# A loop over 16 images, written out on the five engines of a transformer-block kernel

## The diff under test

On TensorE, ScalarE, VectorE, GpSimd and the DMA-issuing engine the hardware loop becomes a Python loop: the same instructions are written once for each image, the jump and the loop's register are gone, and the values of all waits and the addresses of the transfers are constants.

```diff
-            with sp.Fori(1, IMGS - 2) as it:
+            for it in range(1, IMGS - 2):
                 image(LOOP, it)
             image(LOOP, IMGS - 2, ahead=False)
             image(LAST, IMGS - 1)
...
-            with pool.Fori(1, IMGS - 1) as it:
+            for it in range(1, IMGS - 1):
                 image(LOOP, it)
...
-            with pe.Fori(1, IMGS - 1) as it:
+            for it in range(1, IMGS - 1):
                 image(LOOP, it)
...
-            with sc.Fori(1, IMGS - 1) as it:
+            for it in range(1, IMGS - 1):
                 image(LOOP, it)
...
-            with ve.Fori(1, IMGS - 1) as it:
+            for it in range(1, IMGS - 1):
                 image(LOOP, it)
```

## What the kernel has to compute

```python
def L0(x, ...):                     # x_flat: (16, 1024, 256)
    q, k, v = split(layer_norm(x_flat, g1, beta1) @ w_qkv.T)       # 8 heads of 32
    out = softmax(q @ k.T * 32 ** -0.5) @ v
    y = x_flat + out @ w_proj.T + b_proj
    return y + relu(layer_norm(y, g2, beta2) @ w1.T + b1) @ w2.T + b2

def L1(x, ...):                     # x: (16, 256, 1024)
    f, g, h = wf @ x + bf, wg @ x + bg, wh @ x + bh                # 32 channels each
    x0 = h @ softmax(f.T @ g).T
    return (wv @ x0 + bv) * gamma + x
```

## Where the time went without the edit

| | us |
|---|---|
| median of three runs | 4489.83 (4487.15 to 4490.51) |
| the profiled execution, its own time | 4492.61 |
| its span in the trace | 4490.8 |
| TensorE matmuls, busy | 4111.7 (92%) |
| VectorE, busy | 2581.8 (57%) |
| ScalarE, busy | 2033.3 (45%) |
| GpSimd, busy | 414.1 (9%) |

### Its profile

One profiled execution on the slowest core, in us unless ns is written; L12 is line 12 of the kernel. 1 busy time (PEld: TensorE's weight loads), 2 busy tenths in 40 slices (PEclk: granted clock), 3 DMA queues, 4 the chain that ended last, 5 costly groups with the idle time before them and its releaser, 6 DMA issues.

```text
span 4490.8 us, 57873 instructions
## 1 busy us (share of the span) xinstructions
PE 4111.7 (92%) x19892; PEld 2121.1 (47%) x19892; DVE 2581.8 (57%) x3698; ACT 2033.3 (45%) x2321; POOL 414.1 (9%) x330
## 2 busy tenths in 40 slices
PE   4999999989999898998989999899998989989997
PEld 3345363544535445463454635446354453634534
DVE  3765655656466564756646556564665646566544
ACT  1254545445454453544535444454544535445453
POOL 2100101001010100101001010010101001010000
PEclk8799999989999898998989999899998989989898
DMA  2111101111110111101111011111101111011100
GB/s 82 33 29 40 46 20 47 23 52 33 41 46 20 39 29 41 45 20 39 29 41 46 20 42 26 48 38 41 46 20 39 29 41 45 20 39 29 31 17 10
DMA packets 55306, 159.73 MB, mean 36 GB/s; under 512 B 14800, under 2 KB 17584, under 8 KB 54960
## 3 DMA queue, kind: packets, MB, share of 16 engines
q1 hardware_dynamic: 54960, 155.26, 13.1%
HBM read 36.91 MB, written 16.78 MB: 12 GB/s over the span
## 4 chain that ended last, share of the span: by engine, by line
issue 43%; PE 39%; DVE 7%; POOL 5%; ACT 4%; DMA 1%; SPq 0%; POOLq 0%; ACTq 0%; DVEq 0%
PE lin L535 8%; PE maxp L584 8%; PE lin L617 5%; PE lin L636 4%; PE lin L659 4%; PE lin L640 4%; PE lin L759 3%; DVE mx L1092 3%; POOL sq L456 1%; ACT pr L851 1%; POOL xc L473 1%; POOL sq L450 1%; DMA qs<-negm 1%; PE maxp L596 1%; PE lin L733 1%
## 5 line engine op out<-in xcount | busy, mean ns | idle before, releaser
L1092 DVE TENSOR_REDUCE mx<-maxp 128x1 f32<-128x512 f32 x2304 | 1544.4, 687 | 1000.3 <-PE maxp L584 982.1
L851 ACT ACTIVATE pr<-lin 128x1024 f32<-128x1024 f32 x1152 | 1144.1, 1022 | 1266.9 <-PE lin L617 1266.4
L584 PE MATMUL maxp<-ks,qs 96*128 96x512 f32 x2304 | 1083.0, 488 | 109.7 <-issue 27.2
L584 PEld LDWEIGHTS maxp<-ks,qs 96*128 96x128 f32 x2304 | 452.6, 201 | 1067.8 <-DVE mx L1092 886.8
L617 PE MATMUL lin<-qs,ks 97*128 97x512 f32 x2304 | 806.6, 440 | 88.9 <-DMA qs<-negm 47.1
L617 PEld LDWEIGHTS lin<-qs,ks 97*128 97x128 f32 x2304 | 446.9, 202 | 372.3 <-issue 221.6
L636 PE MATMUL lin<-pr,vals 128*32 128x512 f32 x4096 | 559.1, 618 | 1.6 <-ACT pr L851 1.2
L640 PE MATMUL lin<-pr,ones 128*32 128x512 f32 x4096 | 546.0, 605 | 0.0
L535 PE MATMUL lin<-act,w_s 128*128 128x512 f32 x1536 | 374.5, 398 | 20.2 <-DVE act L1164 20.2
L659 PE MATMUL lin<-ks,w_s 128*128 128x512 f32 x1024 | 333.6, 407 | 0.0
L535 PEld LDWEIGHTS lin<-act,w_s 128*128 128x128 f32 x1536 | 287.9, 189 | 93.8 <-issue 25.2
(11 more groups left out here) (119 smaller groups left out, 3311.8 us busy)
## 6 DMA issues: line engine op xcount, KB each, us to landing
qs<-xc SPq DMA_DIRECT2D x192, 128.0 KB, 2.4
ks<-y SPq DMA_DIRECT2D x192, 128.0 KB, 2.4
qs<-act SPq DMA_DIRECT2D x192, 128.0 KB, 2.4
ks<-act SPq DMA_DIRECT2D x192, 128.0 KB, 2.4
xc<-in_x SPq DMA_DIRECT2D x16, 1024.0 KB, 4.9
xin<-in_x SPq DMA_DIRECT2D x16, 1024.0 KB, 6.9
out_y<-y SPq DMA_DIRECT2D x32, 512.0 KB, 2.7
xc<-in_w SPq DMA_DIRECT2D x2, 512.0 KB, 4.6
```

Source lines behind the costliest of these rows:

```text
L584: last = pe.matmul(bank, q[:, t * P:t * P + P], k[:, columns(n)], start=True, stop=True)
L851: nc.scalar.activation(pr[:, idx % 4, :, :], lin[:, idx % 2, :, :], ACT.Exp, scale=scale).then_inc(exp_done, 1)
L1092: V.tensor_reduce(mx[:, n, item:item + 1], bank, AX.X, ALU.max).then_inc(ring_read, 1)
```

## On the chip

New time over old: 0.9847, so faster.

The kernel takes 4422.44 us (median of four runs, 4417.35 to 4423.74) where the kernel before takes 4490.17 us in the same series: 67.7 us less, a ratio of 0.9847 with a 95% interval of 0.983 to 0.9864. In a second series of five runs it took 4414.56 us beside 4487.74 us, 73.2 us less (0.9838, 0.9823 to 0.9854). The forecast was 4400 us, with a range of 4372 to 4430. The profiled execution of the kernel after took 4417.35 us, with a span of 4415.6 us; that of before had 4490.8 us, so the two traces differ by 75.2 us. That is more than the medians do, since the traced run of after is the fastest of its four.

What follows compares the result with a forecast made beforehand. The prediction took TensorE, busy 92% of the span, to set the pace alone; removing its jumps, 6.81 us each, 13 times, saves 88.5 us from the kernel before, giving 4400 us, range 4372 to 4430.

Steps and rivals of the forecast that it cites:

- TensorE alone sets the pace at the boundary: At the image boundary, the other engines wait for TensorE's first scores and maxima; TensorE is busy for 92% of the span.
- Nothing counted for the register arithmetic before the waits: Before TensorE's waits in each loop image: removing this arithmetic was counted as no gain, at most a small extra.
- The rival, that straight programs arrive too slowly: In written-out images of five engines: nine code stalls per image, about 345 us, giving 4746 us; chance of slower 0.04.
- The sum, 88.5 us: Total saving at TensorE's jumps: 2.74 us before and 4.07 us after the first scores, 6.81 us, 13 times.
- the first stall: TensorE idle before a new image's first scores after a jump back: 2.74 us, charged 13 times.
- the second stall: TensorE idle before a new image's first maxima after a jump: 1.90 us, within the 4.07 us charged per jump.
- the matmul term: Slower matmuls after a jump, within the 4.07 us charged after the first scores; 43.9 us over 13 jumps.

Runs made afterwards that it cites:

- run 77: The loop written out on TensorE alone, the other four engines keeping theirs, against the kernel before: 4409.27 us beside 4485.97 us, 76.7 us less.

## Afterwards

### Why the prediction was right, and which term was too large

**The main cause.** At the end of each pass TensorE jumps back to the head of its loop, and the code there arrives only after the jump has begun (the jump begins 3.69 to 4.14 us before the first scores, the first packet 2.67 to 3.14 us before them, the second 0.25 to 0.82 us after them): TensorE stands still for about 2.9 us before the first scores of the next image and for about 2.1 us before its first maxima, 13 times each, 65.4 us in all. Written out, no such wait is left, and the kernel takes 67.7 us less (4490.17 to 4422.44). With the loop and all its register waits kept, and one instruction added that announces the jump on TensorE, the kernel fell from 4485.97 to 4406.34 us, 79.6 us. Both waits were gone, and the jump's own record fell from 3.32 us or more to 0.39 us or less. That one run shows both that the late code is the cost and that a jump without a packet of code in the 14 us ahead of the first scores leaves no idle time there.

**TensorE alone sets the pace at the boundary: right.** With the loop written out on TensorE alone the kernel took 4409.27 us beside 4485.97 us; with it written out on the four other engines alone, 4485.22 us. The other engines jump back too, but they wait for TensorE's scores anyway: at the first boundary ScalarE stood idle for 4.70 us before its first exponential.

**Nothing counted for the register arithmetic before the waits: right.** With TensorE's images written out but its waits still on a register, the kernel took 4407.52 us, no more than with constants. The forecast had taken the first stall off a loop image and was left with 269.20 - 2.74 = 266.5 us (it says 266.4) for an image with its arithmetic but without its jump; the median image of the kernel after, without either, is 266.1 us.

**The rival, that straight programs arrive too slowly, at nine stalls per image: did not happen.** No wait of TensorE ends by "issue" in the kernel after, though about ten packets of its code come in each image, 158 in all where the loop took 200. The nine stalls per image were the author's assumption; the written-out images have none.

**The sum, 88.5 us: too large by 15 to 21.** Measured were 67.7 us in one series and 73.2 us in another. The forecast charged each of 13 jumps with 2.74 us of idle time before the first scores and with 4.07 us after them. The 4.07 us are the difference between image 1, entered without a jump, and image 2, entered by one. How they divide is in the trace of before (window, length, TensorE busy, granted clock), with one wait of image 1:

```profile
423.58:692.78 269.20, 251.09 (x1243) 0.96 0.14 36
692.78:966.05 273.27, 254.47 (x1240) 0.94 0.14 36
...
427.51 0.50 PE L584 MATMUL maxp<-ks,qs 96*128 96x512 f32 x1 [1.68 <-DVE mx L1092]
```

Only 0.69 us of the 4.07 are idle time, since image 1 has a wait of 1.68 us for VectorE where image 2 has the second stall of 1.90 us and 0.60 us of that wait. The other 3.38 us are matmuls at a lower clock. Over 13 jumps the sum was thus 44.6 us of idle time and 43.9 us of matmuls. The traces gave 52.4 and 22.8 us. The term that was too large is the matmuls at the low clock:

- The forecast let every image run as image 1 did once its stall was taken off, at 266.5 us: 14 images would be 3730.4 us, and in the kernel after they took 3740.7.
- The idle time came back as counted and a little more: the two stalls gave 65.4 us, the wait for the maxima's transfers 5.3 (47.1 to 41.8 us), and the wait for VectorE's maxima took 18.3 back (15.8 to 34.1 us). That is the 52.4; the rest of the idle time cancels.
- In other runs more of the matmul term came back. TensorE was busy for 4111.7 us before and 4088.9 us with all five programs written out, but 4069.4 us with TensorE's alone written out, and 4068.1 us, 43.6 less, with the jump announced. These are single traces: the kernel with only the other four written out, as slow as before, had 4101.7 us, so each difference is uncertain by some 10 us.
- TensorE's clock still falls in every image (in the kernel after it was granted at half, 0.5, for 17.1 to 30.7 us in each of images 1 to 14), and how long it stays low differs between images that do the same work. In the kernel after, image 5 lasts from 1490.64 to 1756.53 us and image 6 from 1756.53 to 2026.65, 265.9 against 270.1 us. The clock in the first 19 us of the two (window, length, TensorE busy, granted clock):

```profile
1490.64:1494.64 4.00, 2.33 (x12) 1.00 0.00 0
1494.64:1499.64 5.00, 5.00 (x20) 0.66 0.00 0
1499.64:1509.64 10.00, 9.91 (x58) 1.00 0.01 2
1756.53:1760.53 4.00, 2.32 (x12) 1.00 0.00 0
1760.53:1765.53 5.00, 4.93 (x16) 0.61 0.00 0
1765.53:1775.53 10.00, 10.00 (x40) 0.68 0.00 0
```

In both images TensorE stands still for 1.7 of the first 4 us, mostly for VectorE, and the clock falls after that; whether this pause is what brings it down was not tried. In the last 10 us of these windows one image gets through 58 matmuls at the full clock (1.00) and the other through 40 at a mean of 0.68, in part at the half clock (0.50 from 1766 to 1770 us). Three images of that trace (6, 8 and 10) ran like the second, at 270.1 us each, 4.0 us over the median of 266.1. Summed over images 1 to 14, the half clock held for 386 us before, 300 us after, 263 us with TensorE alone written out, and 249 us with the announced jump, where the gain was largest. That the whole change keeps the clock low a little longer than TensorE's part alone (4414.56 against 4408.72 us, side by side) is measured; why it does is open.

### What to carry to other kernels

The hardware loop here cost what stood at its jump on TensorE, the engine that sets the pace: 65.4 us of idle time in 13 jumps. So count the waits that occur once per pass there, and look in the DMA queues for program code that moves in them; the arithmetic that turns the loop's register into wait values was free here (4407.52 us with it, 4409.27 us without). Where such a stall stood, announcing the jump on that one engine gave at least as much (79.6 us) as writing out all five programs (67.7 and 73.2 us). Price the idle time as a gain, but give the slow-clock matmuls behind it a range: against one trace of before, half of the 43.9 us counted for them came back with all five programs written out (22.8 us) and about all with the jump announced (43.6 us), with a pause for VectorE left in both (1.60 and 1.68 us at the first boundary).

### What was not expected of the hardware

The jump's own record on TensorE is 0.08 us in the kernel before when it is not taken, 3.32 to 3.78 us when it is, and 0.34 to 0.39 us when it is taken and announced, so most of it was the wait for code. On the other four engines a jump that is taken has a record of 0.045 to 0.063 us. All these records are of one instruction, COMPARE_BRANCH. One announcement per pass removed both stalls, also the one after the first scores, which had been expected perhaps to stay. And 43% of "issue" in the chain that ended last meant nothing for the time: it stood at 43% before and in a run 77 us faster, and at 3% in a run as slow as before.
